# A two-component recurrence stepped by pairs of time steps, with pair matrices and skipped states made in bulk

**Trace summary.** The page is one execution under the profiler, slowest core; times in us unless marked ns, Lnnn a source line. Parts: engine busy times, 40 slices in busy tenths (PEclk is TensorE's granted clock), DMA queues, the critical chain, the costliest instruction groups (busy, mean ns, idle before and its releaser), DMA issues.

```text
span 431.0 us, 9447 instructions
## 1 busy us (share of the span) xinstructions
PE 296.2 (69%) x2552; PEld 241.5 (56%) x2552; DVE 284.4 (66%) x1397; ACT 217.7 (51%) x617; POOL 193.0 (45%) x209
## 2 busy tenths in 40 slices
PE   0723988993977768950485378089997668988840
PEld 0722977982952457720234262058877667977730
DVE  4676683371846996889899988998539683326220
ACT  1741766461877956412650445036645855765620
POOL 2005677777670067532000000067774217778772
PEclk9999999896975999995598558569999979998995
DMA  6941125225110012130000030012124303255310
GB/s 214 419 143 28 48 52 148 53 46 148 43 53 12 3 44 50 40 110 1 0 1 0 2 97 1 0 39 56 54 52 137 105 10 108 75 170 151 73 42 0
DMA packets 27904, 30.46 MB, mean 71 GB/s; under 512 B 4414, under 2 KB 23104, under 8 KB 27600
## 3 DMA queue, kind: packets, MB, share of 16 engines
q1 hardware_dynamic: 21600, 16.74, 12.0%
q0 software_dynamic: 6256, 13.12, 11.7%
HBM read 17.98 MB, written 12.32 MB: 70 GB/s over the span
## 4 chain that ended last, share of the span: by engine, by line
PE 35%; DVE 31%; ACT 9%; issue 9%; POOL 8%; DMA 6%; DVEq 1%; ACTq 0%; POOLq 0%; SPq 0%
PE y_ps L603 12%; DVE state L1215 6%; DVE step_pf L1211 5%; PE h_ps L589 4%; POOL y_rows L446 3%; PE h_ps L591 3%; PE h_ps L590 3%; PE h_ps L523 3%; DMA xs<-x_rows,from_row 3%; DMA step_pf<-last_rows,from_row 3%; ACT xn L705 2%; PE shared L651 2%; POOL out L440 2%; DVE stats L880 2%; DVE x L1124 2%
## 5 line engine op out<-in xcount | busy, mean ns | idle before, releaser
L758 ACT ACTIVATE hT<-h_ps,b 128x128 f32<-128x128 f32 x368 | 104.9, 368 | 54.3 <-PE h_ps L591 53.0
L430 POOL DMA_INDIRECT xs<-x_rows,from_row x69 | 67.6, 980 | 137.6 <-DVE from_row L1053 117.2
L603 PE MATMUL y_ps<-w,hT 128*128 x736 | 108.2, 292 | 8.7 <-DVE xs L1115 4.2
L603 PEld LDWEIGHTS y_ps<-w,hT 128*128 128x128 f32 x736 | 93.3, 199 | 14.2 <-issue 11.5
L446 POOL DMA_INDIRECT y_rows<-xs,to_row x69 | 69.8, 1011 | 62.6 <-DVE xs L1115 44.2
L589 PE MATMUL h_ps<-xT,w 128*128 128x128 f16 x368 | 74.4, 229 | 8.1 <-ACT xT L748 7.0
L591 PE MATMUL h_ps<-xT,w 128*128 128x128 f16 x368 | 74.3, 229 | 0.0
L590 PE MATMUL h_ps<-xT,w 128*128 128x128 f16 x368 | 73.8, 228 | 0.0
L748 ACT ACTIVATE xT<-xT_ps 128x256 f16<-128x256 f16 x92 | 35.7, 391 | 39.4 <-PE xT_ps L576 39.0
L505 PE MATMUL shared<-ident,xn 128*128 128x128 f32 x96 | 22.2, 379 | 46.1 <-ACT xn L705 46.1
L1215 DVE TENSOR_REDUCE state<-step_pf 128x16 f32<-128x48 f32 x256 | 51.1, 199 | 3.8
(11 more groups left out here) (122 smaller groups left out, 462.7 us busy)
## 6 DMA issues: line engine op xcount, KB each, us to landing
x_rows<-xhl SPq DMA_DIRECT2D x12, 256.0 KB, 3.1
xhl<-y_rows SPq DMA_DIRECT2D x12, 256.0 KB, 3.4
x<-x_in SPq DMA_DIRECT2D x8, 256.0 KB, 7.7
step_pf<-w_in SPq DMA_DIRECT2D x1, 2048.0 KB, 10.1
w<-w_in SPq DMA_DIRECT2D x1, 2048.0 KB, 15.4
xs<-x_rows,from_row POOLq DMA_INDIRECT x69, 3.4
y_rows<-xs,to_row POOLq DMA_INDIRECT x69, 2.3
last_rows<-x SPq DMA_DIRECT2D x4, 256.0 KB, 2.9
```

The source lines that it names most:

```text
L430: pool.indirect_dma_start(out=to[:, i, :], out_offset=None, in_=rows, in_offset=bass.IndirectOffsetOnAxis(ap=from_row[p][:, i:i + 1], axis ...
L603: ins = pe.matmul(y_ps[i % 2][:, 0:D], hT[i % 2][:, c * P:(c + 1) * P], flat[:, bass.ds(e * F + c * D, D)], start=(c == 0), stop=(c == FC ...
L758: act.activation(hT[i % 2][:, c * P:(c + 1) * P], h_ps[i % 2][:, c * P:(c + 1) * P], ACT.Gelu, bias=b1[:, bass.ds(e * FC + c, 1)], scale=1 ...
```

**Starting point.**

| | before |
|---|---|
| device time, median of 3 runs | 435.59 us |
| profiled execution, span | 431.0 us |
| TensorE matmul busy | 296.2 us (69%), 2552 instructions |
| VectorE busy | 284.4 us (66%), 1397 instructions |
| ScalarE busy | 217.7 us (51%), 617 instructions |
| GpSimd busy | 193.0 us (45%), 209 instructions |
| chain that ended last | PE 35%, DVE 31%, ACT 9%, issue 9%, POOL 8%, DMA 6% |

**Computes.**

```python
def attn(u, ...):                       # u: (16, 256, 128)
    omega = clip(softplus(u @ W_omega.T + b_omega), 1e-4, 100.0)
    zeta = sigmoid(u @ W_zeta.T + b_zeta)
    A = omega * omega
    S = 1.0 / (1.0 + DT * DT * A)       # DT = 0.01
    d = 1.0 - zeta
    F = u @ W_B.T + b_B                 # (16, 256, 128): 64 for z, 64 for y
    def step(x, inp):                   # 256 steps, each needs the one before
        z_new = d_t * (S_t * z - DT * A_t * S_t * y)
        y_new = d_t * (DT * S_t * z + S_t * y)
        x_new = concat(z_new, y_new) + F_t
    return xs @ C.T + u @ D_mat.T

x = x + 0.5 * ffn(layernorm(x))         # ffn: argmax expert, exact gelu, gate
x = x + attn(layernorm(x))
x = x + 0.5 * ffn(layernorm(x))
```

**Change tried.** The recurrence goes over 64 pairs of time steps in each half instead of 128 steps. For every pair, bulk instructions on slices of 32 steps make the product of the two steps' matrices and the pair's joint input; the odd states, which the pairs skip, are filled in bulk for each chunk of `CHUNKS` once its pairs are done. The z component is kept scaled by DT (its input is scaled on the way out of PSUM, and `out_w` by 1/DT), so that a step's matrix is r * (1, -q; 1, 1) with q = DT * DT * omega^2. The factor r, (1 - sigmoid) / (1 + q), was one VectorE reciprocal; now ScalarE makes exp(-softplus(.)) and exp(-ln(1 + q)), and VectorE multiplies the two; VectorE adds the softplus for both quantities at once, by whole parts of 32 to 64 steps. The fixed orders on the three engines are changed to go with it: more of pass 2's tiles stand behind the recurrence, beside the norm and the routing of pass 3.

```diff
-SLICE = 16
+SLICE = 32
+PAIRS = TH // 2
...
-LOGITS_AT = 18
-LAST_BEFORE = 16
+LOGITS_AT = 12
+LAST_BEFORE = NS - 1
 
...
-    ("columns", 0, 2), ("columns", 0, 3), ("proj", 0, 0), ("proj", 0, 1), ("proj", 0, 2),
-    ("tiles", 1, 9, NS), ("outputs", 0, 0), ("outputs", 0, 1),
+    ("columns", 0, 2), ("columns", 0, 3), ("proj", 0, 0), ("proj", 0, 1), ("decay", 0, 0), ("proj", 0, 2),
+    ("decay", 0, 1), ("decay", 0, 2),
+    ("tiles", 1, 9, 16), ("outputs", 0, 0), ("tiles", 1, 16, 21), ("outputs", 0, 1), ("tiles", 1, 21, NS),
+    ("outputs", 0, 2),
     ("columns", 1, 0), ("columns", 1, 1), ("columns", 1, 2), ("columns", 1, 3), ("proj", 1, 0),
-    ("outputs", 0, 2), ("outputs", 0, 3), ("outputs", 0, 4), ("post", 0),
+    ("outputs", 0, 3), ("outputs", 0, 4), ("decay", 1, 0), ("post", 0),
     ("norm", 2, 0), ("norm", 2, 1), ("norm", 2, 2), ("norm", 2, 3),
-    ("logits", 2), ("proj", 1, 1), ("gate", 2), ("outputs", 1, 0), ("rank", 2), ("inverse", 2), ("outputs", 1, 1),
-    ("tiles", 2, 0, 6), ("outputs", 1, 2), ("tiles", 2, 6, 13), ("outputs", 1, 3), ("outputs", 1, 4), ("post", 1),
-    ("tiles", 2, 13, 17), ("norm", 3, 0), ("tiles", 2, 17, LOGITS_AT), ("norm", 3, 1), ("norm", 3, 2),
+    ("logits", 2), ("proj", 1, 1), ("gate", 2), ("rank", 2), ("decay", 1, 1), ("inverse", 2), ("outputs", 1, 0),
+    ("outputs", 1, 1),
+    ("tiles", 2, 0, 2), ("outputs", 1, 2), ("tiles", 2, 2, 4), ("outputs", 1, 3), ("outputs", 1, 4), ("post", 1),
+    ("tiles", 2, 4, 8), ("norm", 3, 0), ("tiles", 2, 8, LOGITS_AT), ("norm", 3, 1), ("norm", 3, 2),
     ("norm", 3, 3), ("logits", 3),
-    ("gate", 3), ("rank", 3), ("tiles", 2, LOGITS_AT, 20), ("inverse", 3), ("tiles", 2, 20, 22), ("slot_gates",),
...
+        pair_m = sb("pair_m", [P, PAIRS, 2, 2, BL])
+        scratch = sb("scratch", [P, NS * 2 * D])
+        pair_pf = scratch[:, 0:PAIRS * 6 * BL].rearrange("p (k r j b) -> p k r j b", r=2, j=3, b=BL)
+        drive = scratch[:, PAIRS * 6 * BL:PAIRS * 10 * BL].rearrange("p (t r b) -> p t r b", r=2, b=BL)
+        w1_raw = scratch[:, 0:E * F].rearrange("p (e f) -> p e f", e=E)
...
-        softplus_arg, softplus_log = zip(*[two_over(xn[h][:]) for h in range(H)])
-        zeta_exp, omega_sq = zip(*[two_over(y_tok[h]) for h in range(H)])
-        decay = sb("decay", [P, BL, TH])
+        omega_sq, decay = zip(*[two_over(xn[h][:]) for h in range(H)])
+        omega_log, zeta_log = zip(*[two_over(y_tok[h]) for h in range(H)])
+        both_args = [xn[h][:].rearrange("p n d -> p (n d)").rearrange("p (c t) -> p c t", t=TH) for h in range(H)]
+        both_logs = [y_tok[h].rearrange("p n d -> p (n d)").rearrange("p (c t) -> p c t", t=TH) for h in range(H)]
+        pair_r = sb("pair_r", [P, SLICE // 2, BL])
+        pair_s = sb("pair_s", [P, SLICE // 2, BL])
+        pair_t = sb("pair_t", [P, SLICE // 2, 2, BL])
+        fill_t = sb("fill_t", [P, SLICE // 2, 2, BL])
+        drive_b = sb("drive_b", [P, 1])
...
+                pe.wait_ge(scan_step[h], hi // 2)
+                pe.wait_ge(odd_filled, chunks_to(h, hi))
+                if (h, c) == (0, 0):
+                    pe.wait_ge(out_w_ready, 1)
                 bank = fill(("outputs", h, c))[:, 0:B * (hi - lo)].rearrange("p (b t) -> p b t", b=B)
                 pe.matmul(bank, d_w[:], uT[h][:, :, lo:hi], start=True, stop=False)
...
+                if (h, part) == (0, 0):
                     act.wait_ge(attn_loaded, 64)
-                v, log = softplus_arg[h][:, :, steps], softplus_log[h][:, :, steps]
-                ins = act.activation(v, product(0), ACT.Identity, bias=proj_b[:, 0:1])
-                drained(ins, ("proj", h, part, 0))
-                k = use_of[("proj", h, part, 0)]
-                act.wait_ge(shared_drained[k % 2], k // 2 + 1)
+                    act.activation(out_w[:, :, 0, :], out_w[:, :, 0, :], ACT.Copy, scale=1.0 / DT)\
+                       .then_inc(out_w_ready, 1)
+                    link(act.activation(drive_b[:], proj_b[:, 2:3], ACT.Copy, scale=DT))
+                for q in range(2):
+                    ins = act.activation((omega_sq, decay)[q][h][:, :, steps], product(q), ACT.Identity,
+                                         bias=proj_b[:, q:q + 1])
+                    drained(ins, ("proj", h, part, q))
+                    k = use_of[("proj", h, part, q)]
+                    act.wait_ge(shared_drained[k % 2], k // 2 + 1)
+                v, log = both_args[h][:, :, steps], both_logs[h][:, :, steps]
                 link(act.activation(log, v, ACT.Abs))
                 link(act.activation(log, log, ACT.Exp, scale=-1.0))
-                act.activation(log, log, ACT.Ln, bias=1.0).then_inc(omega_parts[h], 1)
-                ins = act.activation(zeta_exp[h][:, :, steps], product(1), ACT.Exp, bias=proj_b[:, 1:2])
-                drained(ins, ("proj", h, part, 1))
+                act.activation(log, log, ACT.Ln, bias=1.0).then_inc(logs_ready, 1)
                 if h:
-                    act.wait_ge(scan_step[h - 1], hi)
+                    act.wait_ge(odd_filled, chunks_to(h - 1, hi))
                 elif part == 0:
                     act.wait_ge(w1_low, E)
                 for r in range(2):
-                    ins = act.activation(step_pf[:, steps, r, 2, :].rearrange("p t b -> p b t"),
-                                         product(2 + r), ACT.Identity, bias=proj_b[:, 2 + r:3 + r])
+                    ins = act.activation(drive[:, steps, r, :].rearrange("p t b -> p b t"), product(2 + r),
+                                         ACT.Identity, bias=(drive_b[:], proj_b[:, 3:4])[r], scale=(DT, 1.0)[r])
                     drained(ins, ("proj", h, part, 2 + r))
+
+            def decays(h, part):
+
+                use_tables(exp_and_ln)
+                steps = slice(*PARTS[h][part:part + 2])
+                d, s = decay[h][:, :, steps], omega_log[h][:, :, steps]
+                act.wait_ge(softplus_ready, parts_to(h, part))
+                act.activation(d, d, ACT.Exp, scale=-1.0)
+                act.wait_ge(omega_ready, parts_to(h, part))
+                link(act.activation(s, omega_sq[h][:, :, steps], ACT.Ln, bias=1.0))
+                act.activation(s, s, ACT.Exp, scale=-1.0).then_inc(inverse_ready, 1)
...
-            def coefficients(h, lo, hi):
-
+            def softplus(h, part):
+
+                lo, hi = PARTS[h][part:part + 2]
+                v, log, a = both_args[h][:, :, lo:hi], both_logs[h][:, :, lo:hi], omega_sq[h][:, :, lo:hi]
+                dve.wait_ge(logs_ready, parts_to(h, part))
+                dve.scalar_tensor_tensor(v, v, 0.0, log, ALU.max, ALU.add).then_inc(softplus_ready, 1)
+                yield
+                dve.wait_ge(softplus_ready, parts_to(h, part))
+                yield from link(dve.tensor_scalar(a, a, OMEGA_MIN, OMEGA_MAX, ALU.max, ALU.min))
+                dve.scalar_tensor_tensor(a, a, DT * DT, a, ALU.mult, ALU.mult).then_inc(omega_ready, 1)
+                yield
+
+            matrices_of, made_to = [[], []], [0, 0]
+
+            def apply_step(tmp, q, r, before, force, out, done):
+
+                def both_rows(m):
+                    return m.rearrange("p k (o b) -> p k o b", o=1).broadcast_to([P, m.shape[1], 2, BL])
+
+                yield from link(dve.tensor_tensor(tmp[:, :, 0, :], q, before[:, :, 1, :], ALU.mult))
+                dve.tensor_tensor(tmp[:, :, 1, :], before[:, :, 0, :], before[:, :, 1, :], ALU.add)
+                yield
+                yield from link(dve.tensor_tensor(tmp[:, :, 0, :], before[:, :, 0, :], tmp[:, :, 0, :], ALU.subtract))
+                yield from link(dve.tensor_tensor(tmp, tmp, both_rows(r), ALU.mult))
+                dve.tensor_tensor(out, tmp, force, ALU.add).then_inc(done, 1)
+                yield
+
+            def at_steps(rows, lo, hi, odd):
+
+                return rows[:, :, lo:hi].rearrange("p b (k o) -> p k b o", o=2)[:, :, :, odd]
+
+            def pairs(h, lo, hi):
+
+                n, ks = (hi - lo) // 2, slice(lo // 2, hi // 2)
+                d = decay[h][:, :, lo:hi]
                 part = part_of(h, lo)
-                a, r = omega_sq[h][:, :, lo:hi], decay[:, :, lo:hi]
-                v, log, zeta = (s[h][:, :, lo:hi] for s in (softplus_arg, softplus_log, zeta_exp))
-                dve.wait_ge(omega_parts[h], part + 1)
-
-                yield from link(dve.scalar_tensor_tensor(a, v, 0.0, log, ALU.max, ALU.add))
-                yield from link(dve.tensor_scalar(a, a, OMEGA_MIN, OMEGA_MAX, ALU.max, ALU.min))
-                yield from link(dve.tensor_tensor(a, a, a, ALU.mult))
-                yield from link(dve.tensor_scalar(r, a, DT * DT, 1.0, ALU.mult, ALU.add))
-                n = use_of[("proj", h, part, 1)]
-                dve.wait_ge(shared_drained[n % 2], n // 2 + 1)
-                yield from link(dve.scalar_tensor_tensor(r, zeta, 1.0, r, ALU.add, ALU.mult))
-                yield from link(dve.reciprocal(r, r))
-
-
-            matrices_of, made_to = [[], []], [0, 0]
...
```

(214 more changed lines are left out.)

**Outcome.** Slower: a run takes 8.2% more time than it did.

The changed kernel takes 470.59 us (median of 4 runs, 470.38 to 471.64) where the kernel before takes 435.28 us (median of 4 runs, 434.76 to 437.44): a ratio of 1.082 (95% interval 1.078 to 1.086). The forecast was 404 us; the kernel is 35 us slower instead.

What follows compares the result with a forecast made beforehand. VectorE's instruction stream was taken to bound the kernel from about 145 to 318 us. From 435.6 us, 37 us came off for an earlier recurrence end and 5 us were added behind it: 404 us, range 390 to 420.

Steps and rivals of the forecast that it cites:

- From 145 to 318 us VectorE's instruction stream bounds the kernel: In slices with VectorE 80 to 90% busy, its instruction stream, the recurrence and all interleaved with it, sets the time.
- The recurrence ends 37 us earlier: End of the recurrence: 49 us of removed steps, less 12 us, makes it end 37 us earlier.
- 49 us of steps: VectorE's recurrence: 128 of 256 steps removed, at 0.199 + 0.187 us each, 49 us of work.
- 12 us for overlap and all new waits: Taken off the 49 us, since neighbouring instructions already overlap and new waits appear around softplus, norm and pair slices.
- Behind it I charge 5 us: After the recurrence: nearly all pass 2 tiles run on TensorE beside pass 3's norm and routing (some 40 us), costing 5 us.
- strongest way to the other side: Slower case: ten serial tiles 17 us, fills and softplus 25 us, round trips 10 us, against 49 us of steps: 439 us.
- The exchange of decay and matrix work is about even: VectorE's bulk work: some 57 us removed, 58 us of pair slices, fills and softplus added.

**Why the prediction was wrong.**

**The outcome.** The kernel became 35 us slower, 470.6 against 435.3 us. The main cause is the new fixed order behind the routing of pass 2 (the second expert block's first half), which puts every tile copy of pass 2 behind the recurrence's last step on VectorE. With this order alone in the old kernel, single steps and all, it took 450.8 us against 433.8 us for the kernel before in the same session (+17 us). With the pair arithmetic and ScalarE's logarithms kept but nearly all of the old orders put back, the changed kernel went from 470.6 to 451.7 us (-19 us); of its 21 us of profiled span, 13.4 us came behind the start of the second half's steps and 7.6 us ahead of it. The rest, 17 us (451.7 to 434.5), was lost earlier, where pass 1's tiles (the first expert block's second half) stand beside the first half's steps: the second half's steps began at 244.1 and 227.6 us in these two runs. Going back from ScalarE's Ln and Exp to VectorE's reciprocal, with pass 1's tile copies put back to their old counts of instructions, gave 7.9 us (451.7 to 443.9), and putting those copies closer together among the now wider bulk instructions gave 9.4 us (443.9 to 434.5). The second is the copies' place alone. In the first, the decay and the copies changed together: ScalarE was free for the tiles 8.3 us earlier, VectorE's first copy came 10.2 us earlier, and what the logarithms alone cost stays open, as they weren't tried with early copies.

One rival is the clock that TensorE was granted, a mean of 0.822 in the changed kernel's profile against 0.866. Its matmuls were busy for 295.3 against 296.2 us in sum, so they didn't become slower on the whole; a few us in single stretches aren't ruled out.

**"From 145 to 318 us VectorE's instruction stream bounds the kernel."** This step failed. VectorE was busy for 148.1 of the 169 us up to the last reduction, but the kernel didn't wait for its throughput. It waited for two strings of expert tiles that share VectorE with the recurrence: pass 1's, whose end lets the second half's norm begin, and pass 2's, which TensorE can only run when its rows are routed and its results copied. The start of the second half followed pass 1's last copy in every run: with that copy at 183 to 186 us it came at 226 to 229 us, with the copy at 192.5 us at 237.5 us, and with the copy at 198 to 202 us at 244 to 255 us. With pairs, fills and reciprocal and the tile copies at their old times, VectorE had 16 us less work (268.8 against 284.4 us) and the time stayed the same: 434.5 against 434.9 us. VectorE's idle time simply grew. The end of the stretch was also misread in the kernel before. Its row for 302 to 318 us (busy us of PE, PEld, DVE, ACT, POOL) has VectorE busy for half of it and TensorE for all of it, with pass 2's tiles and the outputs:

```profile
302.00:318.00 16.00, 15.98 (x165) 13.95 (x164) 7.78 (x39) 10.51 (x36) 12.35 (x13) 1.00 0.20 54
```

In the changed kernel VectorE was busy for just 121.7 of the 175 us from 145 to 320 us.

**"The recurrence ends 37 us earlier."** It ended 7.7 us later (322.0 against 314.3). From first step to last reduction the first half took 63.4 in place of 82.4 us, and from first to last reduction the second took 70.4 in place of 88.4 us, 37 us in all. But the forecast's 37 us (49 us of steps less 12 us for overlap and all new waits) were to hold the new waits too, and these came on top, outside the two stretches. The 12 us were far too small. The first step came 13.5 us later (152.3 against 138.8 us). Between the halves there were 4.7 us before, and now 35.9 us, from 215.7 to 251.6 us: pass 1's last copy came at 199.9 in place of 183.4 us, and from there to the second half's first reduction it took another 9 us more, for ScalarE's round trips and a pair slice with no steps beside it. Together that is 13.5 + 31.2 - 37.0 = 7.7 us. Two of VectorE's waits stand in that gap, 19 us in sum, the first for everything that leads up to the logarithm:

```profile
237.78 1.22 DVE L1188 SCALAR_TENSOR_TENSOR xn<-xn,xhl 128x1024 f32<-128x1024 f32 x1 [12.90 <-ACT xhl L818]
246.38 0.43 DVE L1220 TENSOR_TENSOR xn<-xn,xhl 128x256 f32<-128x256 f32 x1 [6.18 <-ACT xhl L837]
```

**"Behind it I charge 5 us."** It cost 30 us (146.8 against 116.7 us from the last reduction to the end). I had taken the norm and routing of pass 3 (the second expert block's second half) for 40 us in any case, with room in them for pass 2's tiles. There was none for free. From the last reduction to the last post addition (of the recurrence's outputs to x) it took 9.6 us longer (22.8 against 13.2 us), and from the placing of pass 3's tokens to the end 5.0 us. The largest part lies between: in the kernel before it is 25 us from the last post addition to the matmul that places pass 3's tokens, in the changed one 41 us, and TensorE runs the second layer of 12 of pass 2's tiles in it where it ran 5 (96 and 42 matmuls, eight a tile). TensorE's timelines, the kernel before and then the changed one:

```profile
352.61 0.56 PE L551 MATMUL shared<-in_tile,in_lane 128*128 128x23 f16 x16 [0.81 <-DVE in_lane L1034]
```

```profile
385.41 0.56 PE L571 MATMUL shared<-in_tile,in_lane 128*128 128x23 f16 x16
```

Those last additions are at 327.6 and 344.8 us. In stretches, the changed kernel's routing (busy us of PE, PEld, DVE, ACT, POOL) and then that of the kernel before:

```profile
345.00:386.00 41.00, 32.27 (x323) 30.52 (x324) 22.56 (x87) 26.89 (x77) 20.16 (x21) 0.83 0.28 72
```

```profile
328.00:353.00 25.00, 17.29 (x173) 16.00 (x171) 19.53 (x76) 17.50 (x46) 4.97 (x5) 0.86 0.27 77
```

TensorE has 15 us more work in it, and the stretch is 16 us longer. This was the forecast's own "strongest way to the other side": tiles made serial, 17 us, plus dependent bulk work and round trips, 439 us in all. It had this mechanism and was too small, since the part behind the recurrence cost 30 us, and since it took the starts of both halves as unmoved.

**"The exchange of decay and matrix work is about even."** 57 us were to go and 58 us to come. By the sums of VectorE's groups 52.9 us went and 62.8 us came, so the new bulk work is 10 us dearer; 128x256 products of the fill and the pair took 0.59 us, where at most 0.43 us had been taken. The steps went from 99.1 to 51.9 us, close to the 49 us forecast. VectorE's busy time fell by only 27 us (284.4 to 257.5), because it counts overlapping instructions once and there was less overlap left: the durations add up to 59 us more than the busy time before and to 46 us more after.

**ScalarE's part.** The first half's projections hold ScalarE from 133.4 to 160.5 us, against 131.7 to 145.5 us before, and the Gelu tables and pass 1's tiles come behind them. It does the softplus for both quantities (each of its three steps takes 1.06 us for 1024 columns in place of 0.63 for 512), then an exponential, a logarithm and an exponential in place of one exponential, and waits up to 6.1 us for VectorE in between. With the old orders put back, the first step came at 150.6 us with the logarithms and at 143.6 us with the reciprocal; the copies that changed between these two runs stand behind that point, so these 7 us are the decay's. The Trainium skill, "ScalarE: Activation LUTs", section "What ACT_TABLE_LOAD costs", gives an activation with immediate scale and bias as 186 ns + 0.833 ns per column, so by estimate 1.04 us for 1024: the trace agrees, with 1.06 us. Removing the longest of these waits alone, by an earlier softplus, let ScalarE start the tiles 4.7 us sooner and left the kernel at 471.9 us, as VectorE's first copy of them came at 168.0 us against 164.8 us.

**What to carry to other kernels.**

A high busy share of an engine that runs a fixed order says little about what its relief is worth: look for the strings of other work that are interleaved in it, and at when their last member leaves. When instructions are merged or widened, an interleaving counted in instructions has to be counted anew in time; here that alone was worth 9.4 us. When a serial stage shrinks, don't push the parallel work that ran beside it behind it: the order alone cost 17 us, and routing the work 18 us earlier returned nothing (476.9 against 470.6 us) while its copies stood behind the last step.

**What the runs showed of the hardware.**

In the changed kernel, three step instructions of VectorE took 0.91 to 1.03 us in place of 0.19 us. VectorE's timeline of the changed kernel, and beside it GpSimd's:

```profile
207.71 1.03 DVE L1281 TENSOR_TENSOR scratch<-pair_m,state 128x32 f32<-128x32 f32 x1
```

```profile
207.61 1.08 POOL L477 TENSOR_TENSOR xhl<-xhl,gate 128x512 f32<-128x512 f32 x1 [6.06 <-DMA xhl<-y_rows]
208.77 1.35 POOL L478 TENSOR_TENSOR x<-x,xhl 128x512 f32<-128x512 f32 x1
```

VectorE's product of two SBUF inputs, issued just behind GpSimd's, ended as that did (208.74 and 208.69 us). The Trainium skill, "SBUF — State Buffer", section "Summary: rules for kernel authors", says that of a VectorE instruction with two SBUF inputs and a GpSimd one that reads SBUF the second to issue blocks until the first is done; these rows agree. A table load of ScalarE cost 1.28 us here, with the activation ahead of it ending at its start and the next one beginning at its end (160.51, 160.53, then 161.82 us). The Trainium skill, "ScalarE: Activation LUTs", section "What ACT_TABLE_LOAD costs", gives 1.28 us for the load and another 1.38 us of drain for every switch, 2.66 us in all; the trace shows the load and no drain, and the measurement decides.
